# Gram matrices of a fast-weight layer in 64x64 tiles of TensorE, in four PSUM groups instead of eight

**Trace summary.** One profiled execution on the slowest core, in us unless ns is written; L12 is line 12 of the kernel. 1 busy time (PEld: TensorE's weight loads), 2 busy tenths in 40 slices (PEclk: granted clock), 3 DMA queues, 4 the chain that ended last, 5 costly groups with the idle time before them and its releaser, 6 DMA issues.

```text
span 104.2 us, 2276 instructions; the slowest of 8 cores (102.2 to 104.2 us)
## 1 busy us (share of the span) xinstructions
PE 80.6 (77%) x796; PEld 60.3 (58%) x796; DVE 75.4 (72%) x245; ACT 59.0 (57%) x170; POOL 29.2 (28%) x63
## 2 busy tenths in 40 slices
PE   6955988999869998974299927737999998873940
PEld 6924536688758777733265717626887775461420
DVE  4454216896999999999679503986389779988781
ACT  4044468777622348999005797256778997451710
POOL 3230000000050000000036200917777675838310
PEclk9999999999995579999855899997599999998596
DMA  2597679496581000000000000000000000000001
GB/s 44 140 205 134 98 210 236 98 362 184 176 280 43 0 6 6 0 6 0 0 0 3 0 0 0 6 0 0 0 0 0 0 0 3 6 0 3 0 0 50
DMA packets 4691, 5.99 MB, mean 58 GB/s; under 512 B 1432, under 2 KB 3624, under 8 KB 4520
## 3 DMA queue, kind: packets, MB, share of 16 engines
q1 hardware_dynamic: 4680, 5.85, 22.0%
HBM read 5.57 MB, written 0.28 MB: 56 GB/s over the span
## 4 chain that ended last, share of the span: by engine, by line
DVE 40%; PE 31%; ACT 13%; issue 5%; POOL 4%; DMA 4%; SPq 2%; POOLq 0%; DVEq 0%; ACTq 0%
PE ps L347 8%; PE ps L517 4%; DVE yt L1033 4%; PE ps L367 4%; DVE pr_s L1024 4%; DMA lay_s<-in_lay 4%; PE ps L503 4%; DVE Qx L1157 3%; PE ps L531 3%; ACT pb L712 3%; DVE DG L930 3%; PE ps L561 2%; POOL pb L819 2%; DVE gh L937 2%; ACT feat L623 2%
## 5 line engine op out<-in xcount | busy, mean ns | idle before, releaser
L712 ACT ACTIVATE pb<-ps,mx 128x128 f32<-128x128 f32 x32 | 11.3, 373 | 3.2 <-DVE mx L1173 3.2
L347 PE MATMUL ps<-xT,wqk_s 128*128 128x256 f32 x32 | 10.3, 464 | 2.4 <-ACT xT L614 1.6
L503 PE MATMUL ps<-Kx,Qx 128*128 128x128 f32 x64 | 9.5, 298 | 2.9 <-ACT pb L712 2.0
L920 DVE SCALAR_TENSOR_TENSOR KQ<-feat 128x512 f32<-128x512 f32 x8 | 5.5, 691 | 7.4 <-ACT feat L623 7.4
L503 PEld LDWEIGHTS ps<-Kx,Qx 128*128 128x128 f32 x64 | 8.6, 209 | 3.7 <-issue 2.8
L623 ACT ACTIVATE feat<-ps 128x512 f32<-128x512 f32 x16 | 8.4, 590 | 3.7 <-PE ps L347 3.7
L367 PE MATMUL ps<-KQ 64*128 64x80 f32 x128 | 9.2, 293 | 1.5 <-DVE DG L930 1.5
L367 PEld LDWEIGHTS ps<-KQ 64*128 64x128 f32 x128 | 8.3, 201 | 3.1 <-issue 2.8
L347 PEld LDWEIGHTS ps<-xT,wqk_s 128*128 128x128 f32 x32 | 6.6, 224 | 5.4 <-ACT xT L614 1.9
L819 POOL TENSOR_TENSOR pb<-pb,rden 128x512 f32<-128x512 f32 x7 | 7.9, 1122 | 6.0 <-DVE rden L1178 5.8
L354 PE MATMUL ps<-ones 128*128 128x128 f32 x48 | 8.4, 339 | 1.0 <-DVE ones L906 1.0
(11 more groups left out here) (147 smaller groups left out, 177.0 us busy)
## 6 DMA issues: line engine op xcount, KB each, us to landing
ctx_s<-in_ctxT SPq DMA_DIRECT2D x1, 1024.0 KB, 5.5
fw_f<-in_fw SPq DMA_DIRECT2D x1, 768.0 KB, 9.0
wqk_s<-in_wqk SPq DMA_DIRECT2D x2, 256.0 KB, 4.3
wqk_s<-in_wqk SPq DMA_DIRECT2D x1, 512.0 KB, 9.2
wv_s<-in_wv SPq DMA_DIRECT2D x1, 512.0 KB, 11.8
wo_s<-in_wo SPq DMA_DIRECT2D x1, 512.0 KB, 5.0
tri_s<-in_tri SPq DMA_DIRECT2D x2, 128.0 KB, 9.6
xw_s<-in_xw SPq DMA_DIRECT2D x1, 256.0 KB, 5.7
```

The costliest lines, as they stand in the source:

```text
L347: mm = nc.tensor.matmul(p_qk[:, u % 2, TOK * a:TOK * a + TOK], wqk_s[:, u, a, :], xT[:, :], start=True, stop=True)
L503: mm = nc.tensor.matmul(p_s[:, u % 2, P * i:P * i + P], Qx[e][:, u % RING, i // 2].rearrange("p h b -> p (h b)"), Kx[e][:, t, :], start=Tr ...
L712: last = nc.scalar.activation(pb[:, u % 2, i, :], p_s[:, u % 2, P * i:P * i + P], ACT.Exp, bias=mx[:, u % 2, i:i + 1], scale=-1.0, accum_o ...
L920: nc.vector.scalar_tensor_tensor(out=KQ[:, u // PC, :, u % PC].rearrange("p b a t -> p b (a t)"), in0=ex[:, u % 2, :].rearrange("p (b n) - ...
```

**Timings so far.**

- time, median of 3 runs: 105.52 us (105.12 to 106.56)
- span of the profiled execution, slowest of 8 cores: 104.2 us (the others from 102.2)
- VectorE busy: 75.4 us, 72%
- TensorE busy, matrix products: 80.6 us, 77%
- ScalarE busy: 59.0 us, 57%
- share of VectorE / TensorE / ScalarE in the chain that ended last: 40% / 31% / 13%
- TensorE in the Gram products (L367): 128 instructions, 9.2 us busy

**Reference program.**

```python
q = elu(q) + 1; k = elu(k) + 1
k = k / sum(k); q = q / sum(q)
denom_acc = cumsum(k, over time)
key_denom = einsum('bhld,bhld->bhl', shifted, k)      # shifted: denom_acc one step back
beta = beta * key_denom; k = k / (key_denom + EPS)
denominator = einsum('bhld,bhld->bhl', denom_acc, q)
def step(W, (qt, kt, vt, bt)):
    delta = bt * (vt - W @ kt)
    W = W + outer(delta, kt)
    return W, W @ qt
out = scan(step); out = SCALE * out / (denominator + EPS)
```

**Patch.** The slots of KQ become pair 0, pair 1, ones, pair 2, pair 3. The stationary operand is two pairs (64 columns) and the moving one the same two pairs and the ones (48 columns), so that each position and head half has two products instead of one, into partitions 0 to 63 and 64 to 127. Eight positions fill a group, and each chunk has two groups instead of four. The copies into DG are of 32 partitions by 256 elements instead of 32 by 128, and the sums of 64 by 16 instead of 64 by 8. Groups 0 and 1, which stood between the last projections as before, now hold the whole of chunk 0; groups 2 and 3 are chunk 1.

```diff
-B4 = 4
-NQ = B // B4
+B8 = 8
+NQ = B // B8
...
-GW = (PC + 1) * T
+SLOTS = (0, 1, 3, 4)
+ONES_SLOT = 2
+GW = 3 * T
...
         def p_gram(n):
 
-            return ps[:, 2 + 2 * (n % 2):4 + 2 * (n % 2), 0:B4 * GW].rearrange("p e (b w) -> p e b w", b=B4)
+            return ps[:, 2 + 2 * (n % 2):4 + 2 * (n % 2), 0:B8 * GW].rearrange("p e (b w) -> p e b w", b=B8)
 
         def gram_rows(n, k):
 
             c, g, r = n // NQ, n % NQ, slice(32 * k, 32 * k + 32)
-            return (DG[r, c, 0:T, :, B4 * g:B4 * g + B4],
-                    p_gram(n)[r, :, :, T * k:T * k + T].rearrange("p e b s -> p s e b"))
+            w = T * (SLOTS[k] - 2 * (k // 2))
+            return (DG[r, c, 0:T, :, B8 * g:B8 * g + B8],
+                    p_gram(n)[r, :, :, w:w + T].rearrange("p e b s -> p s e b"))
 
         def gram_sums(n, half):
 
             c, g, r = n // NQ, n % NQ, slice(64 * half, 64 * half + 64)
-            return DG[r, c, T, :, B4 * g:B4 * g + B4], p_gram(n)[r, :, :, T * PC]
+            return DG[r, c, T, :, B8 * g:B8 * g + B8], p_gram(n)[r, :, :, T * (ONES_SLOT - 2 * half)]
...
                 o = p_gram(n)
-                for k in range(B4):
-                    for e in range(2):
-                        r, b = slice(64 * e, 64 * e + 64), B4 * g + k
-                        mm = nc.tensor.matmul(o[:, e, k, :], KQ[r, c, b, 0:PC].rearrange("p u a t -> p (u a t)"),
-                                              KQ[r, c, b, :, 1, :], start=True, stop=True)
+                for k in range(B8):
+                    for v in range(2):
+                        for e in range(2):
+                            r, b, lo = slice(64 * e, 64 * e + 64), B8 * g + k, SLOTS[2 * v]
+                            mm = nc.tensor.matmul(o[64 * v:64 * v + 64, e, k, :],
+                                                  KQ[r, c, b, lo:lo + 2].rearrange("p u a t -> p (u a t)"),
+                                                  KQ[r, c, b, 2 * v:2 * v + 3, 1, :], start=True, stop=True)
                 mm.then_inc(gram_full, 1)
...
# TensorE's order (in ScalarE's, the calls of copy_grams(2) and (3) go in the same way)
             project_qk(7)
-            grams(2)
-            grams(3)
+
...
# GpSimd
-            nc.gpsimd.memset(KQ[:, :, :, PC, 1, :].rearrange("p c b s -> p (c b) s"), 1.0).then_inc(kq_ones, 1)
+            nc.gpsimd.memset(KQ[:, :, :, ONES_SLOT, 1, :].rearrange("p c b s -> p (c b) s"), 1.0).then_inc(kq_ones, 1)
...
# VectorE
-                    out=KQ[:, u // PC, :, u % PC].rearrange("p b a t -> p b (a t)"),
+                    out=KQ[:, u // PC, :, SLOTS[u % PC]].rearrange("p b a t -> p b (a t)"),
...
             add_features(6)
             copy_grams(1)
             add_features(7)
-            copy_grams(2)
-            copy_grams(3)
             dve.wait_ge(c_in, 32)
             turn_grams(0)
-            copy_grams(4)
             take_beta()
             prepare(0, 0)
-            copy_grams(5)
+            copy_grams(2)
             prepare(0, 1)
-            copy_grams(6)
             prepare(0, 2)
-            copy_grams(7)
+            copy_grams(3)
             prepare(0, 3)
             turn_grams(1)
```

**Outcome.** The kernel now needs 3.3% less time.

The changed kernel takes 103.25 us (median of 4 runs, 102.11 to 103.88) against 106.04 us for the kernel before in the same comparison; the ratio is 0.967, with a 95% interval of 0.957 to 0.978. The prediction was 103.1 us.

The account below looks back on a forecast made before the run. VectorE was taken to set the end between 25 and 51 us. Copy calls of 4.3 us leaving its path, less 1.9 us staying, make 2.4 us: 105.5 - 2.4 = 103.1 us, range 101.9 to 104.5.

Parts of the forecast that it names:

- The sum: VectorE up to the second Gram transposition: six copy calls (4.3 us) leave, two wider ones (1.9) stay; 2.4 us less.
- Groups copied in VectorE's gaps: Copies of gram groups 0 and 1, all of chunk 0, fall where VectorE waits for ScalarE's features.
- TensorE keeps up: Gram products at 17 to 20 ns each, 1.1 to 1.3 us a group; groups 2 and 3 done by 27.6 us.
- tiles that don't overlap: Rival in the Gram products: 3 us or more a group, late features, about 107.5 us; slower by over 2% given 0.07.
- The gain reaches the end nearly whole: Behind the attention weights everything follows VectorE and no fixed-time transfer binds, so the 2.4 us should reach the end.
- TensorE's earlier finish is slack and earns nothing: TensorE finishing its Gram products earlier was to bring no gain.

Follow-up runs that it names:

- second comparison: Changed kernel run again without edit, against the kernel before: 103.17 us against 105.83 us, ratio 0.974 (0.965 to 0.983).
- second pair of profiles: Profiles of the changed kernel and the kernel before, each run again without edit: 103.17 us (4 runs) and 105.54 us (one run).

**Why the prediction came out right, and which of its terms did not.**

**The cause.** The kernel went from 106.04 to 103.25 us (105.83 to 103.17 in a second comparison). The gain is VectorE's: it makes fewer and wider copies of the Grams on the path. Ahead of the attention weights VectorE works almost without a break (on the slowest core of the changed kernel it was busy for 7.97 of the 8 us from 34 to 42), and from the start of the sixth of the eight feature steps to the second transposition of the Grams it needed 12.3 us before and 10.0 after (medians of eight cores; 12.5 and 9.9 in a second pair of profiles), while the stretch behind it to the last product of the weights stayed at 16.1 to 16.3. With the small tiles alone, and the copies and their order as before, the stretch took 11.9 us and the kernel 105.46 us. With the whole change but VectorE's copies cut into halves again the stretch took 11.5 us and the kernel 103.84 us. The spans of the middle core follow roughly: 102.2 to 102.6 us before, 101.6 to 101.7 with the tiles alone, 100.9 to 101.6 with the halved copies, 99.5 to 100.0 with the whole change. So of 12.3 to 9.9 us some 0.4 belong to faster Gram products (the last features come without a wait), 0.5 to four groups in place of eight, and 1.6 to the wider copies. The tiles are what allows the rest: the kernel's PSUM tile has 512 float32 a bank, and eight positions of 48 columns need 384 of them, where eight of 80 would need 640.

**The sum: right.** It said that six calls of 0.71 us leave VectorE's path and two of 0.95 stay, 2.4 us less; the stretch lost 2.4 (2.6 in the second pair). That the time came out within 0.2 us of the 103.1 predicted is in part luck: the prediction started from 105.5 us, and the kernel before took 106.04 beside the changed one, so the time fell by 2.8 where 2.4 was forecast. The estimate of 410 ns for a row copy of 256 elements measured 420, and a call 0.95 us.

**Groups copied in VectorE's gaps: wrong.** The prediction had the first two, now wider, calls fall into waits for features and cost nothing. VectorE had a gap of 0 to 0.7 us there, by core, where some 0.5 us of added copying was put: from the sixth to the eighth features it took 3.55 us instead of 3.13 (3.50 instead of 3.28), and with narrow copies 4.24. That is 0.2 to 0.4 us lost. It was made good elsewhere: between the eighth features and the first transposition 1.64 us went where two calls of 0.71 were counted, and between the transpositions 1.06 where 2.84 less 1.9 was. The total was right with one term, the cost of the wider calls between the last features, put at nothing, and two a little small.

**TensorE keeps up: right, for the reason given, on all but one core.** It counted on 17 to 20 ns an instruction because tiles that lie apart run at once; a group's 64 took 17 ns each. On one core of the first profile VectorE waited 0.87 us for the first group of chunk 1 (last section). With the same products put tile after tile they took 51 ns each, a group 3.3 us, and the kernel 112.9 us. This was the danger the prediction named, tiles that don't overlap (107.5 us by its count; 103.1 was the forecast); it was real, and on the two cores that kept a granted clock of 1.00 about as large: they took 105.3 and 105.4 us, 5.4 more than the middle core of the changed kernel, where the prediction's count comes to 4.4 more. The time was longer since on the other six cores the clock fell to 0.50 in the long groups. The Trainium skill, "TensorEngine Tiling (Array Packing)", section "Key Properties", states that different tiles can load weights and multiply in parallel; the trace agrees, with 17 against 51 ns. What of the factor of three is the weight load and what the product, no run here separates.

**The gain reaches the end nearly whole: borne out, within the noise.** The time fell by 2.8 us in the first comparison (105.83 to 103.17, 2.7, in the second), and 2.4 lies within both intervals, at the very edge of the first (a ratio of 0.977, with 0.978 as its bound). The rest is open: the median time from the last product of weights to the end was 0.3 to 0.5 us shorter in the changed kernel, with a spread of 1.5 us among cores of one run, and nothing there was changed. The spread goes with the clock: in the changed kernel's profile the core with the longest end (54.5 us) had the lowest mean granted clock, 0.859, and the four with the shortest (52.95 to 53.20) had 0.905 to 0.923. The earlier start that the first profile showed (19.74 us against 20.70 to the sixth features) is chance: the kernel before, profiled again, had 19.99.

**TensorE's earlier finish is slack and earns nothing: mostly right.** With the small tiles alone VectorE's stretch was already 0.4 us shorter, because TensorE's last projections, and so the last features, no longer came late; the prediction had put this at nothing. Behind the Grams the lead earned nothing, and much of it was lost in pauses, as the last section shows.

**What to carry to other kernels.**

Where one engine works without a break ahead of the end, count its instructions by their fixed part: here a copy out of PSUM lasted about 155 ns and 1.04 ns an element (287 ns at 128, 420 at 256; where another copy followed without a wait it came after 0.20 and 0.33 us, so that some 70 ns of the fixed part were left), so halving the number of copies at the same number of elements was worth more than halving TensorE's time for the products. Small tiles pay only if neighbours in the order lie in different tiles; the order of the loops decided between 17 and 51 ns, and at 51 ns eight positions took 3.3 us, more than the 2.1 us of the wide products before. And when wider work is moved into supposed gaps, read the gaps on all cores first: the profile's page shows one of eight.

**What was not expected of the hardware.**

TensorE stood still for its own instructions. In the products of the values with the output weights, which nothing of the change touches, the changed kernel shows idle time ended by "issue", with no engine or transfer to wait for. By core, in the group of this line (busy, mean ns, idle before and what ended it), cores 0 and 2:

```profile
L414 PE MATMUL ps<-wo_s,VT 64*32 64x128 f32 x256 | 4.8, 273 | 5.0 <-issue 4.7 <-ACT VO L674 0.3
L414 PE MATMUL ps<-wo_s,VT 64*32 64x128 f32 x256 | 6.2, 328 | 5.2 <-issue 5.0 <-ACT VO L674 0.3
```

It is 0.7 to 5.0 us on every one of eight cores, and 2.4 to 8.1 in the second profile; before, three cores had 0.3 to 2.1 us and the others none, and in its second profile one had 0.2. With VectorE's copies halved all eight cores had 1.7 to 5.9 us, with the small tiles alone five had 0.4 to 4.3. With the tiles put in turn the number of instructions is the same, but they pass at a third of the rate, and one core of eight shows 0.3 us. With the small tiles alone the last values, which stand between the Grams and this line, took 2.95 us on four cores and 3.96 to 4.54, at a lower granted clock, on the others: the first four paused for 0.9 to 4.3 us, the others for 0 to 0.4. So it comes with the rate at which TensorE uses instructions up rather than with their number.

The traces also support that they are brought in no faster. The pages list the transfers of a queue for instructions (before and after: transfers, MB, share of 16 engines):

```profile
q8 instruction: 6, 0.10, 0.4%
q8 instruction: 7, 0.11, 0.5%
```

Each is of 16 KB. By the times of the single transfers in the traces, all 55 of TensorE's pauses of this kind, in seven profiles of eight cores, ended 1.2 to 2.0 us after such a transfer had ended, where the transfers themselves end 3.2 to 12 us apart. On the slowest core of the changed kernel transfers ended at 32.27 and 36.23 us, and TensorE went on at 33.62 and 37.45. That ties the pauses to these transfers; no run here changed the transfers alone, and what sets their start is open.

Mostly the pauses cost nothing here, since the weighted sum waits for VectorE's weights anyway (for 1.50 us on the slowest core). But of TensorE's lead, 5.6 us when it began the last values (26.74 us instead of 32.37), 2.9 us were left at the last context products (42.70 instead of 45.58). In the first profile TensorE waited only 0.4 us at the weighted sum on one core and not at all on another; in the second it began the first half of that sum 1.5 to 3.4 us after the weights were ready on four of eight cores, and on one of them the second half 1.1 us late. And on one core of the first profile a pause of 1.13 us, followed by a granted clock of 0.56, fell into the Gram products of chunk 1: VectorE waited 0.87 us for them, and the time between the transpositions was 6.62 us there instead of 5.80. So the path is close to passing to TensorE, and a further gain on VectorE may not arrive.

On the fixed part of the copies: the Trainium skill, "VectorE: DVE Perf Modes", section "The TRN2 errata", puts a VectorE operation that reads PSUM at 120 cycles and one more for each element, without a perf mode, at 0.96 GHz. By that a copy of 256 elements would take 392 ns, an estimate from the page's figures. The trace agrees in the price of an element, 1.04 ns, and has a larger fixed part, about 155 ns against 125: the copy took 420 ns.
